# Two mixtures and an attention between them on eight cores: f16 hidden layers with split operands against f32 ones on half the rows each

**Trace summary.** One profiled execution on the slowest core, in us unless ns is written; L12 is line 12 of the kernel. 1 busy time (PEld: TensorE's weight loads), 2 busy tenths in 40 slices (PEclk: granted clock), 3 DMA queues, 4 the chain that ended last, 5 costly groups with the idle time before them and its releaser, 6 DMA issues.

```text
span 106.4 us, 1809 instructions; the slowest of 8 cores (94.5 to 106.4 us)
## 1 busy us (share of the span) xinstructions
PE 90.8 (85%) x662; PEld 58.6 (55%) x662; DVE 55.9 (53%) x208; ACT 38.1 (36%) x77; POOL 31.8 (30%) x59
## 2 busy tenths in 40 slices
PE   5939799999873785694999999999996799999991
PEld 2215438473551543571686766776663367676681
DVE  0273423361389989787745068234276645528350
ACT  4000402685140559721442223202720372245420
POOL 7331042322009898084650060005002406002000
PEclk9995555555699579996555555555799975599999
DMA  3989999900000000000000000000000000000000
GB/s 63 267 206 270 326 336 317 342 35 0 6 3 0 0 0 0 6 3 0 0 0 9 0 0 0 0 0 0 0 6 0 0 0 3 0 0 6 0 12 12
DMA packets 2025, 5.93 MB, mean 56 GB/s; under 512 B 480, under 2 KB 736, under 8 KB 1760
## 3 DMA queue, kind: packets, MB, share of 16 engines
q1 hardware_dynamic: 1872, 5.69, 17.6%
q10 hardware_dynamic: 144, 0.13, 0.4%
HBM read 5.75 MB, written 0.07 MB: 55 GB/s over the span
## 4 chain that ended last, share of the span: by engine, by line
PE 69%; DVE 19%; DMA 4%; issue 2%; POOL 2%; ACT 1%; DVEq 0%
PE PS L644 12%; PE PS L267 7%; PE PS L542 7%; PE PS L535 7%; PE PS L543 5%; PE PS L665 5%; DMA Xg<-in_x_dram 4%; DVE b_top L1243 3%; PE PS L438 3%; PE PS L419 3%; PE PS L784 2%; DVE b_QK L1249 2%; PE PS L525 2%; PE PS L622 2%; PE PS L840 2%
## 5 line engine op out<-in xcount | busy, mean ns | idle before, releaser
L550 ACT ACTIVATE m_hid<-PS,w_inv 128x512 f32<-128x512 f32 x16 | 11.0, 686 | 24.6 <-PE PS L543 24.6
L267 PE MATMUL PS<-zeros 128*128 128x512 bf16 x37 | 14.7, 542 | 1.3 <-POOL zeros L712 1.3
L644 PE MATMUL PS<-m_hid,w 128*64 128x128 f32 x128 | 14.1, 366 | 0.0
L337 POOL TENSOR_TENSOR ln_rstd<-ln_var,nhalf 128x1 f32<-128x1 f32 x8 | 4.4, 553 | 30.2 <-DVE ln_var L332 30.2
L543 PE MATMUL PS<-m_xT,w1l 128*128 128x128 f16 x64 | 12.9, 279 | 0.0
L542 PE MATMUL PS<-m_xT,w1h 128*128 128x128 f16 x64 | 12.8, 277 | 0.0
L542 PEld LDWEIGHTS PS<-m_xT,w1h 128*128 128x128 f16 x64 | 7.7, 125 | 5.9 <-issue 5.9
L644 PEld LDWEIGHTS PS<-m_hid,w 128*64 128x64 f32 x128 | 9.8, 184 | 2.0 <-issue 1.3
L569 POOL TENSOR_TENSOR w1l<-w1t,w1h 128x512 f16<-128x512 f32 x8 | 9.2, 1155 | 1.0 <-ACT w1h L565 1.0
L535 PE MATMUL PS<-bias_sel,biasT 48*128 48x512 bf16 x16 | 8.5, 533 | 0.0
L267 PEld LDWEIGHTS PS<-zeros 128*128 128x128 bf16 x37 | 4.5, 134 | 7.1 <-issue 5.2
(11 more groups left out here) (220 smaller groups left out, 157.8 us busy)
## 6 DMA issues: line engine op xcount, KB each, us to landing
w<-in_w_dram SPq DMA_DIRECT2D x2, 1024.0 KB, 11.9
w<-in_w_dram SPq DMA_DIRECT2D x2, 512.0 KB, 16.1
pack_mask<-in_mask_dram SPq DMA_DIRECT2D x2, 256.0 KB, 5.2
w1b<-in_w1b_dram SPq DMA_DIRECT2D x1, 512.0 KB, 15.0
pack_late<-in_late_dram SPq DMA_DIRECT2D x1, 476.0 KB, 14.1
pack_attn<-in_attn_dram SPq DMA_DIRECT2D x1, 355.5 KB, 7.0
Xg<-in_x_dram SPq DMA_DIRECT2D x1, 320.0 KB, 3.9
pack_attn<-in_attn_dram SPq DMA_DIRECT2D x1, 240.0 KB, 7.2
```

The source lines that it names most:

```text
L267: pe.matmul(bank(at), zeros[:, 0:128], zeros[:, :], start=True, stop=True, skip_group_check=True)
L550: act.activation(mix[l].hid[:, h, units * p:units * (p + 1), :].rearrange("p i x -> p (i x)"), bank(HID_BANK + k % 2), ACT.Gelu, scale=w1_ ...
L644: last = pe.matmul(y_at(p)[C * r:C * r + C, :], w2[l][:, e, c, :], mix[l].hid[:, h, CH * e + c, :], start=(c == 0), stop=(c == CH - 1), sk ...
```

**Starting point.**

- median of 3 runs: 107.99 us (107.73 to 109.64)
- profiled execution, span of its slowest core (3): 106.4 us
- span of the shortest core (0): 94.5 us
- mean granted clock, cores 3 and 0: 0.727, 0.892
- busy on core 3: PE, DVE, ACT, POOL: 90.8, 55.9, 38.1, 31.8 us
- chain that ended last: PE, DVE, DMA: 69%, 19%, 4%
- bytes loaded: 5.75 MB

**Task.**

```python
x = x + conv(_gn(x))                                   # rank-8 masked 1x1 convolution
x = x + attention_1(_gn(x))                            # one head, 256 tokens of 64 channels
t = tokens(x)
t = t + attention_2(_ln_t(t))                          # 8 heads of 8, 4 key heads, rope, causal
t = t + mixture(_ln_t(t), Wg, bg, W1, b1, W2, b2)      # 8 experts, top 2
t = t + attention_3(_ln_t(t))                          # one head of 64, causal
t = t + mixture_ln(_ln_t(t), Wr, br, ln_g, ln_b, W1, b1, W2, b2)

# a mixture (the second one has a LayerNorm with ln_g, ln_b of its own ahead of W1)
for e in range(8):
    h = gelu(xf @ W1[e] + b1[e])                       # 64 -> 256
    out += w_dense[:, e] * (h @ W2[e] + b2[e])         # 256 -> 64, weights: softmax of the two largest logits
```

**Change tried.** It is a rewrite of most stages. W1 is folded with its LayerNorm (centring, gain, shift, bias) by f32 matmuls during the attentions and copied to SBUF by ScalarE; experts 0 to 3 lie on rows 0 to 63 and 4 to 7 on rows 64 to 127, so that a hidden layer is pairs of f32 matmuls of 64 rows each. The first token channel is a constant one and carries the bias. Weights of the centring projections of attention 2 and of the gate are folded in the same way. All splits into parts, the scale bounds, their GpSimd work, the bias matmuls and `w1b` are gone; W1 is loaded once instead of twice per core, and the convolution's mask as one row per half, spread by TensorE. Scores of attention 2 are f32 and go in pairs of key heads. The gate of two experts is a tanh on ScalarE, and its spread over the channels eight f32 matmuls. A mixture pass k = 0..3 is one half of one mixture. In attention 3 ScalarE goes to the exp table once for each half, with two gelus between. `keep_warm` calls drop from 37 matmuls to 22.

Added lines and context of the diff's core (what is removed are the functions printed above):

```diff
+        def mix_tokens(dve, k):
+            l, h = k // HALF, k % HALF
+            i = NORM[l]
+            dve.wait_ge(n.rstd[i], h + 1)
+            dve.tensor_scalar(xp[:, k, :, 1:], twice(T[i][:, h, 1:]), mv[:, i, h, 0:1], lrstd[:, i, h, 0:1],
+                              ALU.subtract, ALU.mult).then_inc(m.xp, 1)
+        def mix_turn(pe, k):
+            pe.wait_ge(m.xp, k + 1)
+            if k:
+                pe.wait_ge(m.gb, k)
+            pe.transpose(bank(ROUTE_BANK)[:, 0:PX], xp[:, k, :, :].rearrange("p d c -> p (d c)"), ident).then_inc(m.xp_ps, 1)
...
+        def mix_hidden(pe, k, step):
+            l = k // HALF
+            pe.wait_ge(m.xpT, k + 1)
+            if step == 0 and k % HALF == 0:
+                pe.wait_ge(s.w1[l], (2, 3)[l])
+            if k == 0 and step == 1:
+                pe.wait_ge(b.on, HALF)
+                pe.wait_ge(s.w1[1], 3)
+            if k:
+                pe.wait_ge(m.hid, 4 * (k - 1) + 2 * step + 2)
+            for i in range(2 * CH):
+                e, c = 2 * step + i // CH, i % CH
+                for r in range(2):
+                    last = pe.matmul(bank(HID_BANK + 2 * step + r)[:, PX * i:PX * i + PX], wc1[l][half_rows(r), e, 128 * c:128 * c + 128],
+                                     xpT[half_rows(r), k, :], start=True, stop=True)
+            last.then_inc(m.h, 1)
+        def mix_gelu(act, k, step, r):
+            act.wait_ge(m.h, 2 * k + step + 1)
+            at = CH * (EP * r + 2 * step)
+            act.activation(hid[:, k, at:at + 2 * CH, :].rearrange("p i x -> p (i x)"), bank(HID_BANK + 2 * step + r), ACT.Gelu)\
+                .then_inc(m.hid, 1)
...
+        def mix_share(act, k):
+            act.wait_ge(m.top, k + 1)
+            act.activation(th[:, k:k + 1], top[:, k, 1:2], ACT.Tanh, bias=top[:, k, 0:1], scale=-1.0).then_inc(m.th, 1)
+        def mix_gate(dve, ch, k):
+            dve.wait_ge(m.th, k + 1)
             ch.done()
+            dve.scalar_tensor_tensor(out=gate[:, k, :], in0=differ[:, k, :], scalar=th[:, k:k + 1], in1=either[:, k, :],
+                                     op0=ALU.mult, op1=ALU.add).then_inc(m.gate, 1)
+        def mix_gates(pe, k):
+            pe.wait_ge(m.gate, k + 1)
+            for p in range(EP):
+                for i in range(2):
+                    last = pe.matmul(bank(ROUTE_BANK)[half_rows(i), PX * p:PX * p + PX],
+                                     gate[:, k, 2 * p + i:2 * p + i + 1].to_broadcast([128, C]), ident, start=True, stop=True)
+            last.then_inc(m.g_ps, 1)
+        def mix_gates_out(act, k):
+            act.wait_ge(m.g_ps, k + 1)
+            act.activation(gb[:, k, :, :].rearrange("p a x -> p (a x)"), bank(ROUTE_BANK), ACT.Copy, scale=0.5).then_inc(m.gb, 1)
...
+        def mix_outputs(pe, k, step, r):
+            l = k // HALF
+            if (step, r, k % HALF) == (0, 0, 0):
+                pe.wait_ge((ld.w2_2, ld.w2_3)[l], 16)
+            if k and step == 0:
+                pe.wait_ge(m.t, k)
+            if k and step == 1:
+                pe.wait_ge(m.prod, 4 * k)
+            p = step + 2 * r
+            pe.wait_ge(m.hid, 4 * k + 2 * step + r + 1)
+            for c in range(CH):
+                for i in range(2):
+                    e = 2 * p + i
+                    last = pe.matmul(y_at(p)[half_rows(i), :], w2[l][:, e, c, :], hid[:, k, CH * e + c, :],
+                                     start=(c == 0), stop=(c == CH - 1), skip_group_check=True)
+            last.then_inc(m.y, 1)
...
+        def third_exp(act, h):
+            act.wait_ge(g3.nmx, h + 1)
+            act.activation(a3.P[:, h, 0:PX * (h + 1)], a3_bank(A3_S, PX * (h + 1)), ACT.Exp, bias=a3.nmx[:, h:h + 1],
+                           accum_out=a3.den[:, h:h + 1]).then_inc(g3.p, 1)
...
+            def first_weights(l, e):
+                to, start = w1_at(l, e)
+                for r in range(2):
+                    turn = less0[half_rows(r), :] if l == 0 else turn_lng[half_rows(r), e, :]
+                    pe.matmul(to[half_rows(r), :], turn, w1[l][half_rows(r), e, :], start=start, stop=False, skip_group_check=True)
+            def first_biases(l, e):
+                to, _ = w1_at(l, e)
+                for c in range(CH):
+                    for r in range(2):
+                        col = CH * (EP * r + e) + c
+                        last = pe.matmul(to[C * r:C * r + 1, PX * c:PX * c + PX], part("late", ("b1_2", "b1_3")[l])[:, col:col + 1], ident,
+                                         start=False, stop=True, skip_group_check=True)
+                last.then_inc(s.w1_ps[l], 1)
...
+            def with_maxima(h, i):
+                pe.wait_ge(b.mx, 2 * h + i + 1)
+                to = bank(2 * i + (4, 0)[h])[half_rows(i), (HW, 0)[h]:(HW, 0)[h] + HW]
                 for r in range(PAR):
+                    last = pe.matmul(to[:, PX * r:PX * r + PX],
+                                     turned[:, h, NKV * r + 2 * i:NKV * r + 2 * i + 2, :].rearrange("p g d -> p (g d)"), ident,
+                                     start=True, stop=True)
+                last.then_inc(b.qM_ps, 1)
+            def turned_scores(h, i):
+                pe.wait_ge(b.qM, 2 * h + i + 1)
+                pair = (2 * i, 2 * i + 1)
+                def to(g, k):
+                    return by_par(bank(g + (4, 0)[h])[:, HW * k:HW * k + HW])
+                for k in range(h + 1):
+                    if k == h:
+                        for g in pair:
+                            causal_mask(to(g, h), mask_nm, start=(h == 0))
+                    for g in pair:
+                        last = pe.matmul(to(g, k), QKT[rows(g), k, PAR, :], QM[rows(g), h, :, :], start=(k < h), stop=True,
+                                         skip_group_check=True)
+                last.then_inc(b.st, 1)
...
+            with_maxima(0, 0)
+            first_weights(1, 2)
+            first_biases(1, 2)
+            turned_scores(0, 0)
+            with_maxima(0, 1)
+            first_weights(1, 3)
+            first_biases(1, 3)
+            turned_scores(0, 1)
             with_maxima(1, 0)
+            summed(0, 0)
+            turned_scores(1, 0)
+            summed(0, 1)
+            valued(0, 0)
+            valued(0, 1)
+            with_maxima(1, 1)
+            turned_scores(1, 1)
+            summed(1, 0)
             projected(0)
+            valued(1, 0)
+            summed(1, 1)
+            valued(1, 1)
+            def outputs(k, step):
+                for r in range(2):
+                    mix_outputs(pe, k, step, r)
+            mix_turn(pe, 0)
+            mix_logits(pe, 0)
+            mix_hidden(pe, 0, 0)
             projected(1)
+            mix_hidden(pe, 0, 1)
+            mix_gates(pe, 0)
+            outputs(0, 0)
             mix_outputs(pe, 0, 1, 0)
+            mix_turn(pe, 1)
             mix_outputs(pe, 0, 1, 1)
+            mix_fold(pe, 0, 0)
+            mix_logits(pe, 1)
+            mix_hidden(pe, 1, 0)
+            mix_fold(pe, 0, 1)
+            mix_hidden(pe, 1, 1)
+            mix_gates(pe, 1)
+            outputs(1, 0)
+            third_turn(pe, 0)
             mix_outputs(pe, 1, 1, 0)
+            third_projected(pe, 0)
             mix_outputs(pe, 1, 1, 1)
+            third_scores(pe, 0)
+            mix_fold(pe, 1, 0)
+            mix_fold(pe, 1, 1)
+            keep_warm(pe, HID_BANK, WARM["third_scores"])
+            third_probabilities(pe, 0)
+            keep_warm(pe, HID_BANK, WARM["third_probabilities"])
+            third_values(pe, 0)
+            keep_warm(pe, HID_BANK, WARM["third_values"])
+            third_turn(pe, 1)
+            keep_warm(pe, HID_BANK, WARM["third_turned"])
+            third_projected(pe, 1)
+            keep_warm(pe, HID_BANK, WARM["third_query"])
+            mix_turn(pe, 2)
+            third_scores(pe, 1)
+            mix_logits(pe, 2)
+            mix_hidden(pe, 2, 0)
+            mix_hidden(pe, 2, 1)
+            third_probabilities(pe, 1)
+            mix_gates(pe, 2)
+            third_values(pe, 1)
+            outputs(2, 0)
+            mix_turn(pe, 3)
+            outputs(2, 1)
+            mix_fold(pe, 2, 0)
+            mix_logits(pe, 3)
+            mix_hidden(pe, 3, 0)
+            mix_fold(pe, 2, 1)
+            mix_hidden(pe, 3, 1)
+            mix_outputs(pe, 3, 0, 0)
+            mix_gates(pe, 3)
+            mix_outputs(pe, 3, 0, 1)
+            outputs(3, 1)
+            mix_fold(pe, 3, 0)
+            mix_fold(pe, 3, 1)
...
+            maxima_out(0, 0)
+            maxima_out(0, 1)
+            second_exp(0, 0)
+            second_exp(0, 1)
+            maxima_out(1, 0)
+            second_exp(1, 0)
+            first_weights_out(1, 2, 1)
+            maxima_out(1, 1)
+            second_exp(1, 1)
+            first_weights_out(1, 3, 1)
+            act.activation(warm[:, 2:3], warm[:, 0:1], ACT.Gelu)
+            mix_turned(act, 0)
+            mix_share(act, 0)
+            for step in range(2):
```

(149 more changed lines are left out.)

1184 lines of the change are left out of this document (386 added, 798 removed).

**Estimate beforehand.** The prediction took one chain to bound the kernel, alternating between VectorE and TensorE until 47 us, then TensorE's alone. It summed 108 - 9 - 5 + 5 + 2 + 1 + 2 = 104, less some 4: 100 us, range 93 to 107.

**Outcome.** The kernel now needs 11.5% less time.

| | before | after |
|---|---|---|
| median, measured side by side | 108.26 us (107.73 to 109.64, 4 runs) | 96.22 us (95.28 to 97.44, 4 runs) |
| ratio, with 95% interval | | 0.885 (0.870 to 0.899) |
| profiled execution, span of its slowest core | 106.4 us (core 3) | 95.6 us (core 4) |
| span of the shortest core | 94.5 us | 89.6 us (core 2) |
| granted clock, slowest and shortest core | 0.727, 0.892 | 0.875, 1.000 |

The profiled execution after is the longest of its four (97.44 us), and the kernel before took 103.2 to 110.2 us over its 18 executions, since cores differ in where their clock falls, so a few us between two medians can be that alone.

A forecast was written before the change was run, and what follows sets the result against it.

The forecast's parts named there:

- the way to the other side: f32 weight folding does not fit TensorE's gaps, holds back attention and keeps the clock low: 110 us; slower given 0.13.
- The 9 us of splitting steps: Attention 2 and ahead of each mixture: maxima, bias and token splits and LayerNorm shift folding go, about 9 us less path.
- Pricing the folding of W1 at zero: Folding weights in f32 takes the place of the warming matmuls, so it was counted as costing nothing.
- The 4 us that pairs of heads and a shorter gate chain were to give: Attention 2 exponentiates one head pair while preparing the next; gate chain loses transpose and copy: some 4 us less.
- The hidden layers at 2.1 us a step for 3.0: Mixtures: eight f32 matmuls on half the rows per step; 7 us less at low clock, 4 to 5 us counting high-clock parts.
- the gates at 5 us back: Mixtures: gates become eight f32 matmuls, 2.1 us for some 0.8 us in each of four passes, 5 us added.
- The second visit to the exp table, counted as 1 us: Second half of attention 3: two table loads of 1.28 us amid the gelus, of which 1 us was counted.

**Why the prediction came out on the right side, and which of its steps failed.**

The forecast was 100 us (93 to 107), faster; measured 96.22 against 108.26. The total held by luck, as errors of opposite sign met. On the slowest core of each trace the change gave +4.6 us until the convolution starts, +2.4 from there to the query projection of attention 1, -4.6 in attention 1, +0.6 in attention 2, -14.3 in the first mixture and +0.5 behind it, -10.8 in all (106.4 and 95.6 us). The forecast had most of its gain in and behind attention 2 and next to nothing, on balance, in the mixtures.

**The main cause of the gain is TensorE's clock in the first mixture.** The slowest core before ran that stage wholly at 1.2 GHz, 26.0 us; the changed kernel runs it at 2.4 GHz on every core, in 11.7 us. The kernel before, with a few matmuls on zeros and masks added in TensorE's waits in attention 2 and ahead of the mixture, and nothing taken off, ran it in 15.9 us on the cores that kept the high clock. So 10.1 of the stage's 14.3 us are the clock and 4.2 us are work taken out. Of these the f16 form with its fills is 1.4 us: put back alone in the changed kernel, in its instructions though not its values, it took the stage from 11.6 to 13.0 us and the time from 96.2 to 97.8. The other 2.8 us were not taken apart. This is the worst core, which sets the time; on five of the eight cores before the stage took 18.5 to 20.0 us, as their clock rose again inside it.

The added matmuls alone brought the whole kernel from 108.6 to 101.2 us, 7.4 us of the 12.0. Not all of that is the mixture: of 7.8 us between the slowest cores of the two traces 3.5 lie in it, and 4.1 ahead of it, where the core before had been at 1.2 GHz in attention 1 too and no matmul was added. Between the fastest executions of the two it is 3.1 us (103.47 and 100.42).

The forecast took the low clock for part of the stage's price, and named the clock only as the way to the other side, with the weight folding holding it low. The opposite came: TensorE's waits in attention 2 fell from 7.5 to 0.7 us of 23, the granted clock there rose from 0.87 to 1.00, and it stayed high through the mixture. That the shorter waits are what kept it high fits the run with the added matmuls; which part of the change shortened them enough was not taken apart. The Trainium skill ("TensorE: Matmul & The Clock Gate", Part 1) describes this gate: the throttled state is the default, and activity releases it. The runs do not agree with release by activity alone: the kernel before was busy for 26.00 of 26 us at 0.50. What held it there is open.

**The 9 us of splitting steps taken off the path, most of them in and behind attention 2:** the steps did go, and VectorE's busy time fell from 19.1 to 8.0 of 23 us, but from attention 2's first turn to the first mixture it is 22.8 us before and 23.4 us after. TensorE became what bounds it. This is the largest saving of the forecast that did not come. Pricing the folding of W1 at zero, as if it only took the place of warming matmuls, failed with it: with two of its eight parts left out the stage was 1.2 us shorter and the kernel took 94.8 us. (The forecast also counted these matmuls twice, 32 and 64 for 16 and 32, as each stands as two records.) The 4 us that pairs of heads and a shorter gate chain were to give are not to be seen either.

**The hidden layers at 2.1 us a step for 3.0, and the gates at 5 us back, nothing in the sum:** a new hidden step and the new gates do cost about the same, but both prices were those of the low clock. At the high one a hidden step takes 1.09 us and the gates 1.02 to 1.09 us. The old form of the gates was not put back.

**The second visit to the exp table, counted as 1 us:** 5.4 us. ScalarE changes its function table for each visit, and this load was on the chain of waits: TensorE stood still for 2.27 us behind it, and on seven of the eight cores, which all had this wait, the clock then fell to 1.2 GHz. With one visit the kernel took 90.8 us, 5.4 us less; with both visits but the wait filled by nine matmuls on zeros, 93.5 us. So the fall of the clock costs 2.7 us of the kernel and the wait with its loads the other 2.7 us. This is why nothing is gained behind the first mixture: from attention 3 to the end the slowest cores take 30.9 us before, 31.4 after, and 25.5 with one visit. The two gelus that the visit lets go ahead are worth less: nothing waits for them while attention 3 is unfinished. The Trainium skill ("ScalarE: Activation LUTs", "What ACT_TABLE_LOAD costs") gives 1283 ns for a load, as the trace has it, and a drain beside it for 2.66 us in all; here the exponential starts 1.43 us after the end of the gelus (74.83 to 76.26), so the measured price of one switch is about the load alone.

**The start was not in the forecast at all.** The convolution begins 4.6 us later (11.8 for 7.2 us), as the pack of its weights lands 7.5 us after its issue, before 4.1; why it lands later is not shown. With that pack loaded ahead of the mask rows, the rows came last on the slowest core and it took 97.4 us. From the convolution's start to the query projection of attention 1 it is 10.2 us for 7.8, with 3.7 us of folding matmuls on the chain, at 1.2 GHz: the folding again. What attention 1 then gives back, 4.6 us, is mostly the clock once more: the core before ran it at 1.2 GHz in 11.7 us, the seven others in 7.5 to 8.9, and the changed kernel takes 6.8 to 7.8.

**What to carry to other kernels.**

Before counting microseconds taken off a stage, look at the granted clock of that stage on the slowest core, and at what TensorE did ahead of it: a wait of 2.3 us cost up to 3.7 us more in the stages behind it, on seven cores of eight, and a few matmuls on zeros in that wait gave it back. Look at all the cores, as the same wait does not bring a fall on each. A term priced from rows at 1.2 GHz and one from rows at 2.4 GHz do not belong in one sum. A visit to another function table inside a stream of gelus is cheap for ScalarE and dear for whoever waits behind it; put all exponentials in one visit unless something is waiting for the gelus.

**What the runs showed of the hardware.**

A low clock can outlast full use: on cores 1, 2 and 3 of the kernel before TensorE was busy with hardly a gap for over 20 us at 1.2 GHz, while the five others rose again after 7 to 11 us in the same code. I had expected it to rise wherever TensorE is busy.

A fall can come behind full use, too, and not on every core. In the kernel before with added matmuls, core 6 was busy without a gap from 48 us and fell at 52 us. In the changed kernel all eight cores waited 2.26 or 2.27 us for the second exponential, and core 2 stayed at 2.4 GHz.

Small VectorE instructions stretched four- to sevenfold while GpSimd worked on large tiles. In the kernel before (core 3):

```profile
38.95 1.16 POOL L569 TENSOR_TENSOR w1l<-w1t,w1h 128x512 f16<-128x512 f32 x1
...
40.17 0.17 DVE L454 CAST bias_parts<-bias_s 128x16 bf16<-128x16 f32 x1
...
40.55 1.16 POOL L569 TENSOR_TENSOR w1l<-w1t,w1h 128x512 f16<-128x512 f32 x1 [0.45 <-ACT w1h L565]
40.58 1.16 DVE L458 CAST bias_parts<-bias_rest 128x16 bf16<-128x16 f32 x1
```

The same cast takes 0.17 us while GpSimd waits and 1.16 us beside its subtraction, and ends with it. After the change the scaling of the convolution's weights, 0.35 us before, takes 1.38 us beside the fills of two tiles of 640 and 768 columns (core 4):

```profile
10.27 0.63 POOL L525 MEMSET b_V<- 128x640 f32 x1
10.35 1.38 DVE L1024 TENSOR_SCALAR conv_w<-conv_a,rstd 128x256 f32<-128x256 f32 x1 [3.57 <-POOL rstd L521]
10.85 0.74 POOL L526 MEMSET b_turned<- 128x768 f32 x1
```

With the two loads swapped it came after those fills, on core 7, and took 0.35 us again:

```profile
8.30 0.74 POOL L526 MEMSET b_turned<- 128x768 f32 x1
...
11.01 0.35 DVE L1024 TENSOR_SCALAR conv_w<-conv_a,rstd 128x256 f32<-128x256 f32 x1
```

The Trainium skill ("GPSIMD Engine Reference", "Specifications") says that the two engines share their SBUF interfaces and contend when VectorE is in a two-port mode or reads two SBUF inputs. The rows agree that the two contend, and they give a price; which of the two conditions held here they do not show. No run here took GpSimd's work away alone.
